# Weighed sums of the even tiles between the key tile and the query tile

### Which function is being tuned?

```python
q = jnp.einsum('bnsd,neod->bneso', sx, wq)        # 4 experts per head
k = jnp.einsum('bnsd,nod->bnso', sx, wk)
v = jnp.einsum('bnsd,nod->bnso', sx, wv)
scores = jnp.einsum('bnesd,bntd->bnest', q, k) * d ** 0.5 + causal
att = jax.nn.softmax(scores, axis=-1)
qkv = jnp.einsum('bnest,bntd->bnesd', att, v)
```

### What was edited?

In the tile loop of TensorE's program the block that issues `values` in even tiles moves from behind the query tile to between the key tile and the query tile. The small jobs stay behind the query tile.

```diff
                         key_tile(g, n, p)
-                        if more:
-                            if p == 0:
-                                wait(pe, f"k_in{(n + 1) % 2}", 64 * (2 * b + (n + 1) // 2 + 1))
-                                wait(pe, f"q_in{(n + 1) % 2}", 192 * (2 * b + (n + 1) // 2 + 1))
-                            wait(pe, "s2_exp", NTILE * g + p)
-                            query_tile(g + 1, (n + 1) % NH, p)
                         if p % 2 == 0:
                             if p >= 4:
                                 if n == 0 and p == 4:
...
                                 values(g, n, p // 2 - 2)
                             elif not (first and n == 0):
                                 values(g - 1, (n - 1) % NH, NSTEP + p // 2 - 2)
+                        if more:
+                            if p == 0:
+                                wait(pe, f"k_in{(n + 1) % 2}", 64 * (2 * b + (n + 1) // 2 + 1))
+                                wait(pe, f"q_in{(n + 1) % 2}", 192 * (2 * b + (n + 1) // 2 + 1))
+                            wait(pe, "s2_exp", NTILE * g + p)
+                            query_tile(g + 1, (n + 1) % NH, p)
                         if p in items:
                             read(pe, *prev)
                             small(b, n, items[p])
```

### What did one profiled run look like?

One profiled execution on the slowest core, in us unless ns is written; L12 is line 12 of the kernel. 1 busy time (PEld: TensorE's weight loads), 2 busy tenths in 40 slices (PEclk: granted clock), 3 DMA queues, 4 the chain that ended last, 5 costly groups with the idle time before them and its releaser, 6 DMA issues.

```text
span 3499.7 us, 61478 instructions
## 1 busy us (share of the span) xinstructions
PE 3071.6 (88%) x24258; PEld 1635.1 (47%) x24258; DVE 2505.4 (72%) x3640; ACT 1913.4 (55%) x2502; POOL 1269.3 (36%) x1904
## 2 busy tenths in 40 slices
PE   8946788879999959999999999999999999999993
PEld 5445344435555434445444444444544444444442
DVE  0075456546666457888888888889888888888881
ACT  0034455534444315666667667667667666666662
POOL 0033111111211122354454454454454455455455
PEclk9966799989999958999999999999999999999996
DMA  6500000000000012222222222222222212222210
GB/s 236 200 1 1 1 1 1 1 1 1 1 1 1 1 39 41 38 46 46 39 47 42 43 45 38 48 42 40 47 41 44 46 36 50 42 39 50 39 28 7
DMA packets 64265, 131.96 MB, mean 38 GB/s; under 512 B 38233, under 2 KB 38361, under 8 KB 61913
## 3 DMA queue, kind: packets, MB, share of 16 engines
q1 hardware_dynamic: 63979, 128.02, 16.8%
HBM read 38.78 MB, written 4.19 MB: 12 GB/s over the span
## 4 chain that ended last, share of the span: by engine, by line
PE 40%; DVE 14%; ACT 6%; issue 3%; POOL 1%; SPq 0%; DMA 0%; POOLq 0%; DVEq 0%
PE exp_ps_o L1769 12%; PE exp_ring L1754 10%; DVE exp_all_max L2073 8%; PE exp_ring L1731 6%; ACT exp_probs L1947 4%; PE exp_ps_m L1800 3%; PE exp_ring L1746 3%; PE exp_ps_m L1784 1%; PE exp_ps_m L1822 1%; DVE exp_mix L2155 1%; PE exp_ps_m L1856 1%; PE exp_ps_m L1817 1%; DVE exp_lg L2141 1%; PE exp_ps_m L1832 1%; PE exp_ps_m L1792 1%
## 5 line engine op out<-in xcount | busy, mean ns | idle before, releaser
L2073 DVE TENSOR_REDUCE exp_all_max<-exp_ring 128x2 f32<-128x1024 f32 (+3 forms) x1280 | 1411.0, 1111 | 216.3 <-PE exp_ring L1746 150.0
L1947 ACT ACTIVATE exp_probs<-exp_ring 128x1024 f32<-128x1024 f32 (+1 forms) x1280 | 1187.8, 937 | 558.9 <-PE exp_ring L1754 556.6
L1754 PE MATMUL exp_ring<-exp_q,exp_k 64*128 64x512 f32 (+3 forms) x3072 | 645.8, 427 | 79.9 <-DVE exp_all_max L2073 74.9
L2310 POOL TENSOR_SCALAR_AFFINE_SELECT exp_probs<-exp_probs 128x256 f32<-128x256 f32 x1024 | 411.2, 415 | 750.0 <-ACT exp_probs L1947 743.1
L1769 PE MATMUL exp_ps_o<-exp_probs,exp_v 128*32 128x512 f32 (+3 forms) x6144 | 640.9, 506 | 0.9 <-POOL exp_probs L2310 0.6
L1731 PE MATMUL exp_ring<-exp_k,exp_q 63*128 63x512 f32 (+3 forms) x3072 | 547.3, 372 | 61.6 <-ACT exp_probs L1947 43.1
L1754 PEld LDWEIGHTS exp_ring<-exp_q,exp_k 64*128 64x128 f32 x3072 | 280.9, 185 | 581.1 <-DVE exp_all_max L2073 281.2
L1731 PEld LDWEIGHTS exp_ring<-exp_k,exp_q 63*128 63x128 f32 x3072 | 290.9, 190 | 127.7 <-ACT exp_probs L1947 67.4
L1746 PE MATMUL exp_ring<-exp_masks 64*128 64x128 bf16 (+1 forms) x3072 | 261.6, 244 | 0.0
L1279 DVE TENSOR_REDUCE att_neg_max<-att_ps_s 128x1 f32<-128x1024 f32 x128 | 156.4, 1224 | 113.7 <-PE att_ps_s L1127 113.7
L1243 ACT ACTIVATE att_probs<-att_ps_s 128x1024 f32<-128x1024 f32 x128 | 131.1, 1024 | 183.7 <-PE att_ps_s L1127 183.7
(11 more groups left out here) (314 smaller groups left out, 4387.6 us busy)
## 6 DMA issues: line engine op xcount, KB each, us to landing
tok_x<-x SPq DMA_DIRECT2D x16, 2176.0 KB, 9.1
exp_q<-exp_q_hi SPq DMA_DIRECT2D x512, 64.0 KB, 2.4
exp_k<-exp_k_hi SPq DMA_DIRECT2D x128, 128.0 KB, 2.4
exp_q<-exp_q_lo SPq DMA_DIRECT2D x256, 64.0 KB, 2.3
exp_k<-exp_k_lo SPq DMA_DIRECT2D x128, 64.0 KB, 2.4
exp_live<-exp_sees SPq DMA_DIRECT2D x256, 32.0 KB, 2.0
exp_q<-exp_m_rows SPq DMA_DIRECT2D x256, 4.0 KB
out<-exp_o SPq DMA_DIRECT2D x16, 256.0 KB, 2.6
```

Source lines behind the costliest of these rows:

```text
L1754: last = nc.tensor.matmul(slot[:, e, at:at + w], k_in[n][64 * e:64 * e + 64, P * kb:P * kb + P], q_in[n][j][64 * e:64 * e + 64, q0:q0 + w] ...
L1947: nc.scalar.activation(probs[:, (NSTEP * g + step) % 3, 2 * j:2 * j + 2, 0:w], ring[2 * (NTILE * g + p) % 3][:, :, 0:w], ACT.Exp, scale=fl ...
L2073: nc.vector.tensor_reduce(out, scores, axis=AX_X, op=ALU.max, negate=True).then_inc(s["s1_max"], 1)
L2310: last = nc.gpsimd.affine_select(block, block, pattern=[[0, 2], [1, P]], base=0, channel_multiplier=-1, compare_op=ALU.is_ge, fill=zero)
```

### How fast was the old version?

| | us | share of the span |
|---|---|---|
| median of three runs | 3511.28 | |
| profiled execution, its own time | 3501.54 | |
| its span | 3499.7 | 100% |
| TensorE matmul busy | 3071.6 | 88% |
| VectorE busy | 2505.4 | 72% |
| ScalarE busy | 1913.4 | 55% |
| GpSimd busy | 1269.3 | 36% |
| mean granted TensorE clock | | 0.939 of full |

### What did the forecast say?

It took TensorE and VectorE as both near full in expert attention, with VectorE no longer able to catch up: 83 us of new VectorE idle time less 43 us of ScalarE waits, 40 us more, gives 3551 us, range 3465 to 3640.

### Faster or slower?

Change in run time: +2.7%.

The kernel became slower: 3603.49 us, median of four runs from 3599.65 to 3620.91, against 3517.41 us before over four runs. The ratio is 1.027, with a 95% interval from 1.023 to 1.030, so 86 us more. The profiled execution took 3604.82 us, its span 3603.1 us, at a mean granted TensorE clock of 0.941 (0.939 before).

A forecast was written before the change was run, and what follows sets the result against it.

The forecast's parts named there:

- The waits for exponentials: TensorE's queries waiting for ScalarE's exponentials in expert attention: nearly all of 42.6 us would go, covered by the values job.
- The loop's length: From even key through values, query and maximum to next even key: 3.07 us plus hand-offs, against 3.30 us for two tiles.
- The late even queries: Even queries 0.8 us later before 209 maxima for which VectorE had idled: 167 us of new VectorE idle time.
- Half of it absorbed, 83 us: Of the 167 us of new VectorE idle time, half taken as absorbed, leaving about 83 us on the path.
- Subtracting the 43 us: The vanished waits on ScalarE, 43 us, taken off the 83 us on the path, leaving 40 us more.
- The case against: VectorE behind at two thirds of maxima, small jobs cover most even ones: about 3470 us; faster by over 1%: 0.24.

### Why was the prediction right in its direction and wrong in its size?

Forecast: 3551 us, 40 us more. Measured: 3603 us, 86 us more. The main cause of the slowdown is the one named in advance: in even tiles the values job came between a key tile, released by a maximum, and the query tile from which VectorE takes its next maximum. Shown by halving the maxima in both orders: the new order is then 39 us faster than the old one (3406.1 against 3445.0 us), where with full maxima it is 86 us slower (3603.5 against 3517.4 us). With the job put ahead of the key tile, which feeds VectorE as unevenly but takes the job out of this loop, TensorE's waits for maxima were 9.1 us and not 143.7; that order lost its time (3760.4 us in all) in 230 us of waits for exponentials.

**The waits for exponentials: right.** The prediction had nearly all of their 42.6 us go, since the values job now covers the odd exponential. None is left in the list of waits.

**The loop's length: mis-sized.** It was put at 0.79 + 1.07 + 1.21 = 3.07 us "plus hand-offs" for two tiles, below the old pace of 3.30 us for two tiles. The 0.79 us for key, query and mask runs only to the start of the values job, 0.08 us before the mask ends, and comes from the old order, where the query's matmuls overlap the key's: there the chain has 0.50, 0.23 and 0.14 us. Behind the values job the query overlaps little. In the new kernel's chain the parts are key 0.50, values 1.00, query 0.43, mask 0.15, maximum 1.24 us and some 0.06 us between engines, 3.38 us in all, longer than the old pace. It is no single case: of 560 even tiles (56 of the 64 heads, worked out from the traces) 313 close such a loop in the new kernel, with a key started within 0.12 us of the maximum's end and VectorE idle before the next even maximum. Their median is 3.38 us, and 228 are longer than 3.30 us. In the old kernel 15 do, with a median of 2.75 us. The values job was put at 0.8 us in the mean, an estimate; eight of ten have 512 columns, and 637.4 us over 640 jobs is 1.00 us.

**The late even queries: the step that failed.** The sum counted a later query only where VectorE had been idle before its maximum: 209 even maxima, each 0.8 us later, 167 us. Even maxima for which VectorE had been behind were put at nothing. Worked out from the traces for 56 of the 64 heads (the fifth to the sixtieth), VectorE's idle time before even maxima rose by 249 us, from 60 to 309 us. In the 155 tiles where it had idled before, the rise is 109 us. The other 140 us come from the 405 tiles where it had not: in 280 of them it now idles. The measured loop fits this: where it is longer than the pace, VectorE's lag is used up tile by tile until the query is what it waits for. Even keys whose weight load starts within 0.12 us of the end of the maximum they wait for rose from 140 to 396 of 560.

**Half of it absorbed, 83 us.** More was: in those heads the idle time before odd maxima fell from 113 to 0 us, because in the old order the values job stood between the even query and the odd one and had made the odd one late, and the idle time before VectorE's other work fell by some 38 us. The prediction named no such gain. What is left of the 249 us is 99 us more of idle time on VectorE as a whole, and the 56 heads take 85 us longer. That the total before maxima between 1300 and 3400 us rose by 149 us, from 195.3 to 344.4, near the 167 us forecast for even ones, is luck: too few late even queries and the forgotten odd ones offset each other. With 249 us in place of 167 the prediction's own sum would give 249 / 2 - 43 = 82 us more.

**Subtracting the 43 us: not a gain here.** The queries that had waited for an exponential were all even ones, 72 of them with 34.6 us in those heads. VectorE had idled only 14 us in all before their maxima and the odd ones behind them, and 159 us before all the others. So with full maxima these waits had hardly cost time, and their going could give hardly any back.

**The case against** said that VectorE was mostly behind, so that a later query costs nothing. It held for single tiles: at one old even tile the maximum started 1.05 us after its scores were there, because side jobs were ahead of it on VectorE. But it failed in 280 of the 405 even tiles that it was about.

The Trainium skill, "Perfetto Trace Analysis", section "Optimization Strategy", advises to find the gaps on the engine that is to be improved and what semaphore ends them, and says that a gap repeating for a stretch can mean too few buffers. The trace agrees that the gap repeats: with three ring slots, the two largest gaps of VectorE within 9 us of the new kernel (from 2460 us on) both stand ahead of even maxima, 0.96 and 0.94 us. Whether more buffers would close them no run here shows; a fourth slot was not tried.

What stays open: the job moved in every second even tile only costs 20 us (tiles 0, 4, 8, 12, 16) or 44 us (tiles 2, 6, 10, 14, 18). The difference comes from more short stretches at half the clock in the second, in 25 of 56 heads against 4; why it has more of them, no run shows. It is also open why, with these stretches taken off, the two together lose only about two thirds of what the whole change loses.

### What carries over to other kernels?

When engines take turns over a ring of buffers, write down for each engine the loop from the end of its work back to its own next input, with everything that the feeding engine does between; a job moved into one engine's cover is moved out of another's. Give the cover to the engine with the longer operation and the higher load: here VectorE, 1.2 us and 88% busy, not ScalarE, 1.0 us and about 67%. Count a later input also where its reader is behind: if the new loop is longer than the pace, the lag is soon used up, here in 280 of 405 tiles. And keep the account on the engine that sets the pace: what a change removes elsewhere is a gain only if that engine's own idle time falls by it.

### What did the runs show of the hardware?

- A maximum over 1024 score columns from PSUM took 1215 ns in the mean, one over 512 columns 689 ns: 512 columns cost 526 ns; by a straight line through the two, an estimate, about 160 ns are there whatever the length. So halving the work doesn't halve the operation; VectorE's busy time for the maxima fell from 1411.0 to 810.0 us in the old order. The Trainium skill, "VectorE: DVE Perf Modes", section on the TRN2 errata, has 120 cycles plus one per element at 0.96 GHz for such a read, from which an estimate is 1192 and 658 ns; the measured ones are 2 and 5% longer.
- Between a maximum's end and the key tile that it releases the chain shows 0.04 us, between the last matmul of a tile and the engine that reads it 0.02 us. Hand-offs are small beside the work in the loop; the job order makes the wait.
- A head of expert attention with a short stretch at half the granted TensorE clock (1.2 GHz) took about 1.4 us longer than the same head without one (36.1 against 34.7 us). Of 56 heads, 14 had one in the old order, 11 in the new one, and 4 and 25 with the job moved in every second even tile only. So orders are best compared at a like clock, or by heads without such a stretch.
